# Other orders around six waits of TensorE, and every expert's routed query weights fetched ahead, in a fused graph-transformer kernel

### What is the reference?

```python
xn = layernorm(x)
x = x + gcn(xn, src, dst) + (linear_attention(xn) @ Wp + bp)     # elu(.)+1 of q and k
y = layernorm(x)
sel = argmax(relu(mean(y) @ r_w1 + r_b1) @ r_w2 + r_b2)          # one of 3 experts
x = x + softmax_attention(y, wq[sel], wk[sel], wv[sel], wo[sel]) # 8 heads of 64
xn = layernorm(x)
x = x + gnn(xn, edge_weight, src, dst) + performer(xn)
# performer: phi(v) = max(exp(-0.5*|v|^2), 1e-8) * exp(min(v @ omega, 50))
z = x
idx_s, idx_t = argmax of the two halves of gelu(mean(z) @ rw1.T + rb1) @ rw2.T + rb2
s = spatial_expert[idx_s](ln(z)); t = ln(z) + temporal_expert[idx_t](ln(z))  # causal
x = z + cross_attention(s, t)
x = x + gelu(ln(x) @ w1.T + b1) @ w2.T + b2
```

### What was edited?

The ring grows from 12 raw slots to 19, and a scratch area of the DMA is set to 1,024 bytes. All four quarters of the query weights of every expert are fetched ahead of the routing, and the query products take all their high parts before any low part. The low parts of both routed query weights are made by GpSimd alone, and those of the two key weights that follow by VectorE alone. In all four attentions the second value tile stands behind the scores of the second pair of heads instead of the first, and the inverted sums are made and spread elsewhere. The first tile of mix_p runs its high passes ahead of the turning of the counts. The attention table is turned ahead of layer 1 instead of in the midst of the first expert. The performer's norm of k has one column for each head instead of 64, and per_v comes ahead of per_k in the ring. Transposes that only keep TensorE busy are added in six places.

```diff
-RAW = 12
+RAW = 19
...
 WEIGHTS = (["mix_v", "mix_k", "mix_q", "gnn", "mix_p", "ffn_q", "ffn_k", "ffn_v", "ffn_o", "graph",
-            "per_k", "per_v", "per_q", "per_o", "sp_q", "sp_k", "sp_v", "tm_q", "tm_k", "tm_v",
+            "per_v", "per_k", "per_q", "per_o", "sp_q", "sp_k", "sp_v", "tm_q", "tm_k", "tm_v",
             "sp_o", "cr_q", "tm_o", "cr_k", "cr_v", "cr_o"]
...
     out = []
     for p in range(HP + 2):
-        out += [f"{a}.s{h}" for h in pair_of(p)] + [f"{a}_v.1"][0:p == 0] + meanwhile(a, p)
-        out += [f"{a}.t{h}" for h in pair_of(p - 1)] + [f"{a}.r{p - HP + 1}"][0:HP - 1 <= p <= HP]
+        out += [f"{a}.s{h}" for h in pair_of(p)] + [f"{a}_v.1"][0:p == 1] + meanwhile(a, p) + [f"{a}.r0"][0:p == HP]
+        out += [f"{a}.t{h}" for h in pair_of(p - 1)] + [f"{a}.r1"][0:p == HP]
...
 JOBS = (["gateT"] + both("xT0", "mix_v", "mix_k", "mix_q", "gnn") + both("mix.kv")
-        + by_half("mix.num") + ["cnt.late"] + both("mix.oT") + ["cntT"] + both("mix_p", "adj")
-        + both("xT1") + ["r0.hid", "r0.out"] + both("ffn_q", "ffn_k") + ["attT", "ffn_v.0"]
+        + by_half("mix.num") + ["cnt.late"] + both("mix.oT") + ["mix_p.0", "cntT", "mix_p.1"] + both("adj")
+        + both("xT1") + ["r0.hid", "r0.out"] + both("ffn_q", "ffn_k") + ["ffn_v.0"]
         + attention_jobs("ffn") + both("ffn_o")
-        + ["xT2.0", "g.feat", "per_v.0", "xT2.1"] + both("per_k", "g.msg") + ["per_v.1", "g.hid"] + both("per_q")
+        + ["attT", "xT2.0", "g.feat", "per_v.0", "xT2.1"] + both("per_k", "g.msg") + ["per_v.1", "g.hid"] + both("per_q")
         + ["g.zT"] + both("per.kf", "per.kn", "per.qf", "per.qn")
         + both("per.kv", "g.out") + by_half("per.num") + both("per.oT", "per_o")
         + both("r1.xT") + ["r1.hid", "r1.out"] + both("xT3", "sp_q", "sp_k") + ["sp_v.0"]
...
+QUARTERS_BEHIND = [[0], [1], [2], [3], [4], [5], [], [6, 7]]
...
-CANDIDATES, FETCHED = {"ffn_q": K0, "sp_q": K1}, 2
+CANDIDATES, FETCHED = {"ffn_q": K0, "sp_q": K1}, DC
...
     return next((RING_HOLDS[m] for m in range(n - RAW, -1, -RAW) if RING_HOLDS[m] is not None), None)
-LOW_ON_VECTOR = [4 * WEIGHTS.index(w) + c for w, cs in (("mix_v", (1, 3)), ("mix_k", (3,)), ("mix_q", (1, 3)), ("ffn_q", (2, 3)),
-                                                        ("ffn_k", (1, 3)), ("sp_q", (2, 3)),
-                                                        ("sp_k", (1, 3))) for c in cs]
+LOW_ON_VECTOR = [4 * WEIGHTS.index(w) + c for w, cs in (("mix_v", (1, 3)), ("mix_k", (3,)), ("mix_q", (1, 3)), ("ffn_k", range(DC)),
+                                                        ("sp_k", range(DC))) for c in cs]
 LOW_ON_POOL = [k for k in range(4 * len(WEIGHTS)) if k not in LOW_ON_VECTOR]
 HIGH = both("xT0", "mix.oT", "xT1", "xT2", "g.msg", "per.oT")
...
-                for c in range(FETCHED):
-                    pe.wait_ge(high_done, quarter(w, c) + 1)
-                    passes(c, 0, 0, begin=c == 0)
-                low(0)
-                for c in range(FETCHED):
-                    passes(c, 0, 1)
-                for c in range(FETCHED):
-                    low_ready(pe, quarter(w, c))
-                    passes(c, 1, 0)
-                high(1)
-                low(1)
-                for c in range(FETCHED, DC):
-                    pe.wait_ge(high_done, quarter(w, c) + 1)
-                    passes(c, 0, 0)
-                    passes(c, 0, 1)
+                for i in range(2):
+                    high(i)
+                    for c in (2 * i, 2 * i + 1):
+                        pe.wait_ge(high_done, quarter(w, c) + 1)
+                        passes(c, 0, 0, begin=c == 0)
+                    low(i)
+                    for c in (2 * i, 2 * i + 1):
+                        passes(c, 0, 1)
+                for c in range(DC):
                     low_ready(pe, quarter(w, c))
                     passes(c, 1, 0, end=c == DC - 1)
...
                 for p in range(HP + 2):
                     if p < HP:
                         scores(pair_of(p))
-                    if p == 0:
-                        behind_first_scores()
+                    if p == 1:
+                        behind_scores()
                     for job in meanwhile(name, p):
                         w, j = job.split(".")
                         if job == "tm_q.0":
                         pe.wait_ge(acc_read, 1 + NT * a)
                         pe.wait_ge(att_ready, 1)
+                    if p == HP:
+                        spread_sums(0)
                     for h in pair_of(p - 1):
                         turn_probs(h)
-                    if p == HP - 1:
-                        spread_sums(0)
                     if p >= 2:
                         values(p - 2)
                     if p == HP:
...
             transpose(take("gateT")[:, 0:P], gmax[:, 0:1].broadcast_to([P, P]), ident[:, :])\
                 .then_inc(full_of("gateT"), 1)
             keep_warm(14)
-            to_features("xT0", XN, LN_IN0)
+            turn_tile("xT0", XN, LN_IN0, 0)
+            keep_warm(2)
+            turn_tile("xT0", XN, LN_IN0, 1)
+            keep_warm(3)
             for t in range(NT):
                 high_out(pe, f"xT0.{t}")
             for _ in both_tiles("mix_v", XT):
                         last = transpose(ps[:, u * N + t * P:u * N + (t + 1) * P], table[:, t, token(u)], ident[:, :])
                 last.then_inc(full_of(job), 1)
+            high_out(pe, "mix.oT.0")
+            projected_0 = take("mix_p.0")
+            with_high(projected_0, "mix_p", OT, 0)
             pe.wait_ge(acc_read, 1)
             turn_table("cntT", cnt)
-            for t in range(NT):
-                per_token("mix_p", OT, t, "mix.oT")
+            stored(pe, "mix.oT.0")
+            with_low(projected_0, "mix_p", OT, 0)
+            per_token("mix_p", OT, 1, "mix.oT")
             pe.wait_ge(adj_ready, 1)
             for u in range(NT):
                 stored(pe, f"gnn.{u}")
...
             routed_halves("ffn_q", XT, lambda i: None, turned_whole)
             for j in range(2):
                 per_feature("ffn_k", XT, j)
-            pe.wait_ge(att_ready, 1)
-            turn_table("attT", att)
             per_token("ffn_v", XT, 0)
             attention("ffn", lambda: per_token("ffn_v", XT, 1))
             projected("ffn_o", "ffn")
...
             for c in range(DC):
                 low_ready(pe, quarter("graph", c))
+            pe.wait_ge(att_ready, 1)
+            turn_table("attT", att)
+            keep_warm(3)
             turn_tile("xT2", XN, LN_IN1, 0)
+            keep_warm(3)
             ps = take("g.feat")
             for t in range(NT):
                 high_out(pe, f"xT2.{t}")
...
                 for t in range(NT):
                     ps = take(f"per.{job}.{t}")
                     for p in range(HP):
-                        last = mm(ps[:, token(p)], lhs[:, p, token(t)], omega[:, 1, :] if job == "kf" else halves[:, :],
-                                  start=True, stop=True)
+                        if job == "kf":
+                            last = mm(ps[:, token(p)], lhs[:, p, token(t)], omega[:, 1, :], start=True, stop=True)
+                        else:
+                            last = mm(ps[:, 2 * p:2 * p + 2], lhs[:, p, token(t)], halves[:, 0:P:64], start=p == 0,
+                                      stop=p == HP - 1, skip_group_check=True)
                     last.then_inc(full_of(f"per.{job}.{t}"), 1)
             for j in range(2):
                 stored(pe, f"per_q.{j}")
...
                 per_token("per_o", OT, t, "per.oT")
-            keep_warm(8)
-            to_features("r1.xT", XN, LN_X3)
+            keep_warm(10)
+            turn_tile("r1.xT", XN, LN_X3, 0)
+            keep_warm(2)
+            turn_tile("r1.xT", XN, LN_X3, 1)
             keep_warm(4)
             router_hidden(1)
+            keep_warm(2)
             router_logits(1)
+            keep_warm(4)
             two_chunks("xT3", ZN, LN_Z)
             keep_warm(8)
             routed_halves("sp_q", XT, lambda i: pe.wait_ge(split_high, 1 + i), lambda i: pe.wait_ge(split_low, 2 + i))
...
                                                       ALU.add, ALU.subtract)
                     last.then_inc(read_of(job), 1)
-            def attention(name, behind_first_scores, behind_probs=lambda: None):
+            def attention(name, behind_scores, behind_probs=lambda: None):
                 a, causal = ATTENTIONS.index(name), name == "tm"
+                def invert_sums(j):
+                    hs = slice(4 * j, 4 * j + 4)
+                    stored(dve, f"{name}.s{4 * j + 3}")
+                    link(v.reciprocal(rprob[:, :, hs].rearrange("p t h -> p h t"), psum_[:, hs, :]))
+                    v.tensor_copy(spread(j).rearrange("p t (h n) -> p t h n", n=64),
+                                  rprob[:, :, hs].unsqueeze(3).broadcast_to([P, NT, 4, 64])).then_inc(sums_inverted, 1)
                 for p in range(HP + 1):
```

(93 more changed lines are left out.)

### What does the profiler show before the change?

The page is one execution under the profiler, slowest core; times in us unless marked ns, Lnnn a source line. Parts: engine busy times, 40 slices in busy tenths (PEclk is TensorE's granted clock), DMA queues, the critical chain, the costliest instruction groups (busy, mean ns, idle before and its releaser), DMA issues. The chain is left out here.

```text
span 353.4 us, 6395 instructions
## 1 busy us (share of the span) xinstructions
PE 324.3 (92%) x2203; PEld 274.7 (78%) x2203; DVE 232.8 (66%) x429; ACT 195.6 (55%) x461; POOL 196.0 (55%) x172
## 2 busy tenths in 40 slices
PE   8799998898998799988878899999999989899996
PEld 7589876697765598975678778876899757799884
DVE  4999786646597612487598984528337697899800
ACT  3889779236894322256056896178455792566300
POOL 4797056126898420304224999378285991769910
PEclk9899999999999899999989999999999999999999
DMA  7970600049866250000008985326312562221000
GB/s 238 357 248 2 167 22 0 2 153 311 320 195 171 53 112 0 2 0 2 0 17 276 330 272 198 134 70 208 113 51 101 185 211 80 78 107 58 1 32 30
DMA packets 24402, 43.31 MB, mean 123 GB/s; under 512 B 3634, under 2 KB 3634, under 8 KB 24370
## 3 DMA queue, kind: packets, MB, share of 16 engines
q1 hardware_dynamic: 24082, 42.85, 37.6%
q10 hardware_dynamic: 288, 0.05, 0.1%
HBM read 42.37 MB, written 0.52 MB: 121 GB/s over the span
## 5 line engine op out<-in xcount | busy, mean ns | idle before, releaser
L1996 POOL TENSOR_TENSOR wl<-wraw,wh 128x512 fp32r<-128x512 f32 x123 | 166.5, 1354 | 72.8 <-ACT wh L1707 49.9
L1707 ACT CAST wh<-wraw 128x512 fp32r<-128x512 f32 (+1 forms) x136 | 78.5, 623 | 16.7 <-DMA wraw<-in_ffn_w 5.2
L577 PE MATMUL bank<-XT,wh 128*128 128x256 f32 x208 | 51.9, 288 | 3.2 <-POOL wl L1996 2.1
L577 PE MATMUL bank<-XT,wl 128*128 128x256 f32 x208 | 51.0, 283 | 0.0
L577 PEld LDWEIGHTS bank<-XT,wh 128*128 128x128 f32 x208 | 39.7, 191 | 5.1 <-POOL wl L1996 2.5
L577 PEld LDWEIGHTS bank<-XT,wl 128*128 128x128 f32 x208 | 39.8, 191 | 0.0
L1986 POOL TENSOR_TENSOR rstd<-ve,half 128x1 f32<-128x1 f32 x14 | 8.5, 605 | 49.6 <-DVE ve L1149 49.5
L1770 ACT ACTIVATE PR<-bank,nmax 128x256 f32<-128x256 f32 (+1 forms) x64 | 29.2, 467 | 6.5 <-DVE nmax L1318 3.4
L584 PE MATMUL bank<-XT,wh 128*128 128x256 f32 x208 | 28.7, 283 | 0.0
L1325 DVE COPY PT<-bank 128x512 f32<-128x512 f32 (+1 forms) x32 | 19.8, 646 | 13.3 <-PE bank L869 13.3
L584 PEld LDWEIGHTS bank<-XT,wh 128*128 128x128 f32 x208 | 26.6, 192 | 0.0
(11 more groups left out here) (303 smaller groups left out, 729.9 us busy)
## 6 DMA issues: line engine op xcount, KB each, us to landing
wraw<-in_weights SPq DMA_DIRECT2D x88, 256.0 KB, 3.8
wraw<-in_sp_w SPq DMA_DIRECT2D x22, 256.0 KB, 4.4
wraw<-in_ffn_w SPq DMA_DIRECT2D x20, 256.0 KB, 6.3
wraw<-in_tm_w SPq DMA_DIRECT2D x16, 256.0 KB, 6.0
rslot<-in_rows SPq DMA_DIRECT2D x9, 256.0 KB, 5.5
X<-in_x SPq DMA_DIRECT2D x2, 256.0 KB, 3.2
router_w<-in_routers SPq DMA_DIRECT2D x1, 512.0 KB
out<-ZN SPq DMA_DIRECT2D x2, 256.0 KB, 2.0
```

The source lines that it names most:

```text
L577: mm(ps[:, f * N:(f + 1) * N], part[:, token(2 * (j % 2) + f)], src[0][:, c, :], start=begin, stop=False, skip_group_check=True)
L1707: s.copy(parts(k)[0], raw(k, choice)).then_inc(high_done, 1)
L1996: g.tensor_tensor(lo, raw(k, choice), hi.bitcast(F32), ALU.subtract).then_inc(low_done[0], 1)
```

### How long did it take before?

| what | before |
|---|---|
| median time | 353.4 us (353.17 to 354.09, 3 runs) |
| profiled execution: time, span | 355.16 us, 353.4 us |
| TensorE busy | 324.3 us, 92% |
| VectorE busy | 232.8 us, 66% |
| ScalarE busy | 195.6 us, 55% |
| GpSimd busy | 196.0 us, 55% |
| mean granted TensorE clock | 0.985 |
| read from HBM | 42.37 MB |

### Faster or slower?

Change in run time: -2.6%.

The changed kernel takes 345.26 us (345.06 to 345.47, 4 runs) against 353.75 us for the kernel before beside it: a ratio of 0.9737, 95% interval 0.9707 to 0.9766, or 8.5 us less. A second set of runs gave 345.91 us against 354.87 us, 0.9749 (0.9698 to 0.9799).

A forecast was written before the change was run, and what follows sets the result against it. TensorE was taken to set the time, so only its waits and low clock could be regained: 2.4 + 1.7 + 1.1 + 2 + 1 = 8.2 us, taken as 7.4, for 346.0 us, from 342.0 to 350.0.

The forecast's parts named there:

- TensorE bounds, and only its waits and low clock can be given back: Whole kernel: TensorE is busy nearly all the span; only some 29 us of waiting plus low-clock stretches can be regained.
- The routed weights: Query weights present before routing remove TensorE's waits: 1.2 us around 82 us and 0.5 us at the second router.
- The clock: Low-clock stretches from 12, 120 and 180 us cost 3.9 us; added warming transposes in such gaps give back 2.4 us.
- The table's turning: Attention table's turning moves from a busy stretch into the gap at 116 us; about 1.1 us comes off.
- The attentions: TensorE waits 4.1 us for probabilities; ScalarE can start the second pair some 2.8 us earlier; 2 us counted.
- mix_p and the performer: The mix_p order and the performer's narrow norm give about 1 us together, an estimate.
- The rival, 356 us: GpSimd's query lows and 2.6 MB more candidates delay value and output weights, 1 to 2 us per stage; slower 0.04.

The follow-up runs named there:

- three orders in stages of their own: Changed kernel with old mix_p order, old performer norm and feature-map order, and attention table turned in the first expert again: 349.53 us, ratio 0.9848.
- the six with a part undone: Changed kernel without, one at a time: warming 347.78, routed part 349.26, keys' low-part sharing 348.33, fetch 348.79, new attentions 346.55, three orders (mix_p, performer, table) 349.53 us.

### Why the prediction came out right in its sum, and in which terms it did not

The forecast was 346.0 us, 7.4 us less; 8.5 us were measured (353.75 to 345.26 us), and 9.0 us in a second set (354.87 to 345.91 us). **The main cause, and the largest single one, is the earlier fetch of the two routed experts' query weights together with the new sharing of the query's and key's low parts**: with this part alone on the kernel before, the time fell from 354.87 to 350.90 us, 4.0 us of the 9.0 us; with it alone undone, it rose by 3.4 us, or by 2.2 to 2.6 us in its two runs at full clock. Taken out of the changed kernel one at a time, the parts cost: the routed weights 3.4 us, three orders in stages of their own 3.6 us, the warming 1.9 us, the attentions 0.6 us. That adds up to 9.5 us against 9.0 us, but not term by term: besides the 1 us of clock, 1.1 us of the 3.6 us was a transfer that came late in that run, and one part that shows 1 us in the traces was never taken out (below).

- **TensorE bounds, and only its waits and low clock can be given back.** Right. Its idle time fell by 8.6 us and its busy time by 1.5 us. The mean granted clock of the profile rose from 0.985 to 0.999.
- **The routed weights were put at 1.7 us.** The step that was mis-sized most. The prediction read one stretch, busy for 2.85 of 4 us, and took the fetch for the whole cure. From the first key product to the first value product it was 8.8 us before and 5.8 us after at the first expert, where some 0.7 us of the 8.8 us was the attention table (0.3 us of waiting for it and 0.4 us of turning it), and 7.1 and 5.8 us at the second. Before, their quarters came behind a fetch, a rounding and then either engine's low part. With the fetch kept and only the keys' low parts split between GpSimd and VectorE again, the time is 348.3 us, 2.4 us more, and TensorE waits 2.5 us for GpSimd in the key products of the two experts. GpSimd needs 1.3 us for a quarter and VectorE 0.7 us when each runs alone, and while GpSimd makes the query's four, VectorE can make the key's. With the fetch undone and that sharing kept, it is 348.8 us.
- **The clock was to give back 2.4 us.** The size is near: with the added warming left out the kernel takes 347.8 us, 1.9 us more, though its fastest run (346.35 us) lies within the range of the changed kernel. The place is partly wrong. Without that warming the clock still stays at 1.00 from 12 to 16 us, where it was 0.62 before. There the cure is most likely the wait that keeps GpSimd's first subtraction from running beside VectorE's normalization, which shrinks from 1.59 to 0.55 us, so that TensorE's gap shrinks; no run leaves that wait out. Most of that lead was lost again: it was 2.4 us at 16.5 us of the span and 0.4 us at 51 us. At the start of layer 1 the clock is 1.00 with warming and 0.61 without, over four us. The Trainium skill, in TensorE: Matmul & The Clock Gate, section What's actually happening, says that the throttled state is the default and that activity releases it; the traces agree, with 0.50 from 121 to 124 us, behind the stretch from 117 to 120 us of the kernel before in which TensorE is busy for a fifth to two fifths of the time.
- **The table's turning was to give 1.1 us.** Too much, and the step that failed is the count: the forecast took the price of eight, 1.06 us, but the table has four transposes, and they take TensorE 0.4 us. With the table put back into the first expert, together with the old orders of mix_p and the performer, the stretch from the key products to the scores was 1.2 us longer; but in that run TensorE waited 1.1 us there for a low part behind a late transfer, which the table has no part in. With the table in its old place and only the routed weights changed, the same stretch took 9.1 us, less than the 9.6 us of the changed kernel, where TensorE waits for GpSimd's low part of the value weight instead. So the runs show no gain for it beyond the 0.4 us of the transposes.
- **The attentions were put at 2 us.** Too much. TensorE's wait for probabilities did fall from 4.1 to 1.4 us, but 1.1 us came back ahead of the scores and 0.8 us ahead of the spread sums, and with the old orders in all four attentions the time rises by 0.6 us only, no more than the runs spread. From the first expert's first value product to its output products the time is 21.1 us with the old orders and 21.0 and 21.1 us with the new ones. A wait that sits ahead of one line moves to the next when ScalarE stays as the pace: it was busy for 15.0 of the 17.2 us of the first attention.
- **mix_p and the performer were put at 1 us.** Too little: undone, they cost 0.7 and 1.5 us in their stages. For the performer the wait of 1.3 us that was read is close to its gain; the forecast allowed 1 us for both together and no row gave a reason for so little.
- **The rival, 356 us, with low parts that come later and delay the value weights.** It is real and small. TensorE's waits for GpSimd's low parts in the per-token products rose from 1.2 us to 2.8 us. One of 0.6 us in the first value tile of the first expert is new, and that of the second expert grew from 0.6 to 0.9 us (0.4 us in the second profile). HBM reads rose by 2.6 MB. Transfers take part in the first of these waits: ScalarE's first rounding of that value weight waited 1.0 us for its transfer. Whether the added reads made it late, no run tells.
- **A term that the forecast did not have.** From the first expert's output products to the turning of the next normalized rows it was 8.1 us before, and also with the routed part alone on the kernel before; it is 7.1 us in the changed kernel and in every run with one part of it undone. In the kernel before, GpSimd makes the performer's low parts beside VectorE's two rows for the attention's output, and these take 3.16 us; the change puts the low parts of per_k behind the normalization's GpSimd step, and they take 1.47 us. No run undoes this order alone, so its 1.0 us is read from the traces.

The errors ran against each other: the routed weights, mix_p and the performer were put too low by about 3 us, and 1 us was not seen at all; the attentions were put too high by 1.4 us, the table by 0.7 us and the clock by 0.5 us. That the sum came so near is in part luck.

### What carries over to other kernels?

A chain of fetch, rounding and subtraction was cured here only when each engine's share was ready in the order in which TensorE asks: give each engine a whole weight, the slow one the weight with the longest head start. Size such a change by the length of the whole stage before and its passes after, not by one stretch. Credit a removed wait only with what the next wait of the same engine leaves, above all where another engine is busy for most of the stage. And count a stage between two points that the change does not move: a wait ahead of the first point makes the stage look shorter.

### What was not expected of the hardware?

GpSimd slows VectorE, and a lead of about one us seems to hang on it at the start; no run undoes this order alone. The change also moves GpSimd's bias additions and low parts of mix_p to an earlier place, beside VectorE's hot rows. Timeline of the kernel before:

```profile
36.45 1.28 DVE L1230 SCALAR_TENSOR_TENSOR Q<-PR,PT 128x512 f32<-128x512 f32 x2
37.77 1.66 DVE L1184 TENSOR_SCALAR PR<-iota,edge_f 128x256 bf16<-128x256 bf16 x8
...
44.18 1.66 DVE L1184 TENSOR_SCALAR PT<-iota,edge_f 128x256 bf16<-128x256 bf16 x8
```

And of the changed kernel, first the second set's profile, then the first's:

```profile
33.77 6.06 POOL L2066 TENSOR_TENSOR X<-X,rslot 128x512 f32<-128x512 f32 x4
...
35.61 3.07 DVE L1239 SCALAR_TENSOR_TENSOR Q<-PR,PT 128x512 f32<-128x512 f32 x2
38.72 2.57 DVE L1193 TENSOR_SCALAR PR<-iota,edge_f 128x256 bf16<-128x256 bf16 x8
```

```profile
41.26 5.48 POOL L2015 TENSOR_TENSOR wl<-wraw,wh 128x512 fp32r<-128x512 f32 x4 [1.59 <-issue]
...
43.91 3.70 DVE L1193 TENSOR_SCALAR PT<-iota,edge_f 128x256 bf16<-128x256 bf16 x8
```

The same work of VectorE takes 3.07 instead of 1.28 us, 2.57 instead of 1.66 us and 3.70 instead of 1.66 us, 4.7 us in all, and TensorE's lead goes from 1.5 us at 40 us to 0.4 us at 51 us. The opposite happens behind the first expert's attention. The kernel before, with GpSimd's low parts beside VectorE until 113.5 us:

```profile
91.35 22.18 POOL L1996 TENSOR_TENSOR wl<-wraw,wh 128x512 fp32r<-128x512 f32 x16 [0.77 <-ACT wh L1707]
...
110.92 3.16 DVE L1340 SCALAR_TENSOR_TENSOR OT<-O,OT 128x512 fp32r<-128x512 f32 x2
```

The changed kernel, where GpSimd is done at 103.5 us:

```profile
81.69 21.84 POOL L2015 TENSOR_TENSOR wl<-wraw,wh 128x512 fp32r<-128x512 f32 x16 [3.15 <-ACT wh L1727]
...
106.28 1.47 DVE L1356 SCALAR_TENSOR_TENSOR OT<-O,OT 128x512 fp32r<-128x512 f32 x2
```

The Trainium skill, in SBUF — State Buffer, section Who interferes with whom, says that VectorE and GpSimd share a pair of ports, that tensor_scalar in a two-port mode and instructions with two SBUF inputs take it, and that in a two-port mode the later one blocks for the whole instruction. These rows agree in that a tensor_scalar and an instruction with two inputs both take longer beside GpSimd; who blocked whom they do not show.

The first expert's attention, counted from its first scores, takes 17.2 and 17.3 us in the two profiles of the changed kernel, but 18.1 to 19.5 us in each of the six with a part undone, even where the part is the warming alone. This is mostly no cost of the parts. Counted from its first value product, it is 21.0 and 21.1 us in the changed kernel, 21.1 to 21.4 us in five of the six, and 20.8 us in the kernel before. Only in the changed kernel's two profiles does TensorE wait 0.6 us for GpSimd between the two points, so the scores start 0.7 to 1.0 us later, and what follows them is shorter by about as much. ScalarE, which goes from the roundings straight to the probabilities there and is busy for 15.0 of the 17.2 us, is the likely pace of the whole stage; no run makes it faster. The sixth run, that of all the routed part undone, takes 22.6 us, with the clock at 0.81 and 0.77 in the eight us from 96 us on.

What stays open: why the clock fell there; what the fetch undone alone costs beyond the 1.1 us that its profile shows in the second expert's key products; and why the query products of the second expert take 7.1 us in the changed kernel and 6.4 us in the kernel before.
